# Whole edge tiles on one engine instead of halves on two, in a graph-attention kernel

## The diff under test

Before, in pairs 1 to 7 and in three of four later pairs the first tile's edges are made by VectorE and the second tile's by ScalarE; in every fourth pair from 8 on VectorE makes both with one instruction. After it, pair 1 stays shared, and every other pair's edges are one instruction over 2048 columns on one engine: ScalarE has pairs 2, 4, 6, 9, 12, 14, 17, 20, 22, 25, 28 and 30, VectorE all others. The waits of the loads and of the masks count each engine's own instructions.

```diff
-        def on_scalar(p):
-
-            if p < EARLY_PAIRS:
-                return p > 0
-            return p % 4 > 0
+        ALL_ON_VECTOR = (0, 3, 5, 7, 8, 10, 11, 13, 15, 16, 18, 19, 21, 23, 24, 26, 27, 29, 31)
+        ALL_ON_SCALAR = (2, 4, 6, 9, 12, 14, 17, 20, 22, 25, 28, 30)
 
         def act_edges_before(p):
 
-            return sum(on_scalar(n) for n in range(p))
+            return sum(n not in ALL_ON_VECTOR for n in range(p))
+
+        def dve_edges_before(p):
+
+            return sum(n not in ALL_ON_SCALAR for n in range(p))
...
-                        sp.wait_ge(edge_done, p - ADJ_RING + 1)
+                        sp.wait_ge(edge_done, dve_edges_before(p - ADJ_RING + 1))
...
             def shared_edges(p):
 
                 edges_room(act, p)
-                nc.scalar.activation(edge8[:, p % SIGN_RING, R:PAIR * R], adj_ring[:, p % ADJ_RING, R:PAIR * R], ACT.Sign,
+                cols = slice(0 if p in ALL_ON_SCALAR else R, PAIR * R)
+                nc.scalar.activation(edge8[:, p % SIGN_RING, cols], adj_ring[:, p % ADJ_RING, cols], ACT.Sign,
                                      scale=-1.0).then_inc(act_edge_done, 1)
...
-                if on_scalar(p):
+                if p not in ALL_ON_VECTOR:
                     shared_edges(p)
...
             def edges(p):
+                if p in ALL_ON_SCALAR:
+                    return
                 edges_room(dve, p)
-                cols = slice(0, R if on_scalar(p) else PAIR * R)
+                cols = slice(0, PAIR * R if p in ALL_ON_VECTOR else R)
...
-                    dve.wait_ge(edge_done, p + 1)
-                    if on_scalar(p):
+                    if p not in ALL_ON_SCALAR:
+                        dve.wait_ge(edge_done, dve_edges_before(p + 1))
+                    if p not in ALL_ON_VECTOR:
                         dve.wait_ge(act_edge_done, act_edges_before(p + 1))
```

## What the kernel has to compute

```python
def gat(x, adj, W, b_W, a_vec, b_a):          # x: 8192 x 128 f32, adj: 8192 x 8192 int32 (0 or 1)
    h = x @ W.T + b_W
    a1, a2 = a_vec[:128], a_vec[128:]
    e = (h @ a1)[:, None] + (h @ a2)[None, :] + b_a[0]
    e = where(e > 0, e, 0.2 * e)
    scores = where(adj > 0, e, -9e15)
    return softmax(scores, axis=1) @ h
out = layernorm(x + gat(x, adj, W, b_W, a_vec, b_a), axis=-1)
```

## Baseline

| what | value |
| --- | --- |
| time, three runs | median 152.26 us (151.91 to 152.4) |
| the profiled execution's own time | 151.72 us |
| its span, slowest core (core 1) | 149.9 us |
| spans of the 8 cores | 148.4 to 149.9 us |
| busy share: TensorE / VectorE / ScalarE | 91% / 90% / 84% |
| ScalarE, half of a pair's edges (L376), 128x1024, x25 | 1044 ns each |
| ScalarE, one sign tile (L358), 128x1024, x63 | 1137 ns each |
| ScalarE, scaled from PSUM (L424), 128x258, x8 | 478 ns each |
| idle TensorE ahead of L531, ended by a VectorE mask (L745) | 3.3 us in 5 waits, longest 1.8 us |

### Profiler output for the unedited kernel

The page is one execution under the profiler, slowest core; times in us unless marked ns, Lnnn a source line. Parts: engine busy times, 40 slices in busy tenths (PEclk is TensorE's granted clock), DMA queues, the critical chain, the costliest instruction groups (busy, mean ns, idle before and its releaser), DMA issues.

```text
span 149.9 us, 4194 instructions; the slowest of 8 cores (148.4 to 149.9 us)
## 1 busy us (share of the span) xinstructions
PE 136.2 (91%) x1612; PEld 124.4 (83%) x1612; DVE 134.8 (90%) x369; ACT 126.0 (84%) x167; POOL 11.1 (7%) x25
## 2 busy tenths in 40 slices
PE   4997999979998699999999999999999999999720
PEld 1886899978887699899999999999999999999610
DVE  6659799999999999999999999999999896499970
ACT  3377999879987999999997999999999997257740
POOL 2000302002020002000300040030000000000000
PEclk9999599999999999999999999999999999999985
DMA  5899999999999999999999999999999600001111
GB/s 89 132 310 394 318 300 326 327 349 314 349 335 351 348 332 332 329 343 356 292 328 358 345 334 341 332 330 339 312 335 365 232 13 0 4 2 35 35 48 24
DMA packets 7507, 38.76 MB, mean 259 GB/s; under 512 B 832, under 2 KB 2112, under 8 KB 3520
## 3 DMA queue, kind: packets, MB, share of 16 engines
q1 hardware_dynamic: 7488, 38.51, 77.9%
HBM read 37.98 MB, written 0.52 MB: 257 GB/s over the span
## 4 chain that ended last, share of the span: by engine, by line
PE 45%; DVE 20%; issue 3%; ACT 1%; DVEq 0%; ACTq 0%
PE psum L533 23%; PE psum L531 22%; DVE masks L740 2%; DVE edge L735 2%; DVE high L853 2%; DVE masks L745 2%; DVE scrap L654 2%; DVE y L874 2%; DVE num L860 2%; DVE prod L680 2%; DVE stats L879 1%; DVE parts L703 1%; DVE mv L889 1%; DVE rden L865 1%; DVE mv L884 0%
## 5 line engine op out<-in xcount | busy, mean ns | idle before, releaser
L531 PE MATMUL psum<-parts,masks 128*128 128x258 f16 x512 | 119.8, 275 | 4.2 <-DVE masks L745 3.3
L533 PE MATMUL psum<-parts,masks 128*128 128x129 f16 x1024 | 119.9, 223 | 0.0
L533 PEld LDWEIGHTS psum<-parts,masks 128*128 128x128 fp8e4 x1024 | 100.6, 98 | 7.2
L358 ACT ACTIVATE sign<-s_row,s_neg 128x1024 int8<-128x1024 f32 x63 | 68.6, 1137 | 0.0
L531 PEld LDWEIGHTS psum<-parts,masks 128*128 128x128 fp8e4 x512 | 50.8, 99 | 6.0 <-DVE masks L745 3.6
L376 ACT ACTIVATE edge<-adj_ring 128x1024 int8<-128x1024 int32 x25 | 26.1, 1044 | 1.5 <-DMA adj_ring<-adj_t 1.5
L740 DVE SCALAR_TENSOR_TENSOR masks<-edge,sign 128x512 uint32<-128x512 uint32 (+1 forms) x33 | 22.4, 678 | 2.8 <-ACT edge L376 2.3
L735 DVE TENSOR_SCALAR edge<-adj_ring 128x1024 uint8<-128x1024 int32 (+1 forms) x31 | 24.7, 795 | 0.0
L745 DVE SCALAR_TENSOR_TENSOR masks<-edge,masks 128x512 uint32<-128x512 uint32 (+1 forms) x33 | 22.3, 675 | 0.3
L680 DVE TENSOR_TENSOR prod<-x_all,vk 128x1032 f32<-128x1032 f32 (+1 forms) x17 | 19.8, 1169 | 0.1
L703 DVE SCALAR_TENSOR_TENSOR parts<-prod,parts 128x1032 f16<-128x1032 f32 (+1 forms) x17 | 19.8, 1166 | 0.0
(11 more groups left out here) (87 smaller groups left out, 68.6 us busy)
## 6 DMA issues: line engine op xcount, KB each, us to landing
adj_ring<-adj_t SPq DMA_DIRECT2D x31, 1024.0 KB, 24.6
x_all<-x_groups SPq DMA_DIRECT2D x7, 516.0 KB, 25.9
adj_ring<-adj_t SPq DMA_DIRECT2D x2, 512.0 KB, 8.8
x_all<-x_groups SPq DMA_DIRECT2D x2, 258.0 KB, 4.5
out<-o SPq DMA_DIRECT2D x8, 64.0 KB, 1.6
par<-params SPq DMA_DIRECT2D x1, 128.0 KB, 23.2
par<-params SPq DMA_DIRECT2D x1, 66.0 KB, 2.0
```

The source lines that it names most:

```text
L358: nc.scalar.activation(sign[:, p % SIGN_RING, k * R:(k + 1) * R], s1_row[:], ACT.Sign, bias=s2_neg[:, t:t + 1], scale=-1.0).then_inc(sign_ ...
L531: nc.tensor.matmul(acc_pos(b), mask(0), part(0, 0, PARTS), start=(t == 0), stop=(t == TILES - 1), skip_group_check=True)
L533: last = nc.tensor.matmul(acc_neg(b), mask(1), part(1, lo, lo + DA), start=False, stop=(t == TILES - 1 and lo > 0), skip_group_check=True)
```

## A guess before measuring

VectorE's chain of waits was taken to bound the kernel until TensorE is full at 61.5 us. Lags of +1.3 us by pair 8 and about +2 at pair 10 leave TensorE 1.5 to 2 late: 153.8 us, 152.2 to 154.9.

## Timing with the edit

Change in run time: +1.3%.

| | before | after |
| --- | --- | --- |
| time, median | 152.08 us (4 runs beside those of after) | 153.9 us (153.68 to 154.22, 4 runs) |
| ratio to before | | 1.0129, 95% interval 1.0105 to 1.0154 |
| span, slowest core | 149.9 us (core 1) | 151.9 us (core 0) |
| spans of the 8 cores, median | 149.1 us | 150.9 us |
| busy TensorE / VectorE / ScalarE | 136.2 / 134.8 / 126.0 us | 135.9 / 134.7 / 124.6 us |

A forecast was written before the change was run, and what follows sets the result against it.

The forecast's parts named there:

- Only what happens before about 62 us reaches the end: TensorE, full from pair 11's mask at 61.5 us: only changes to VectorE's order before about 62 us reach the end.
- VectorE's bare sum over pairs 2 to 7: VectorE's edges: 0.69 us removed per ScalarE pair, 1.23 instead of 0.69 per VectorE pair; saves about 0.7 us.
- Pair 2 waits because its transfer lands late: ScalarE's whole edges can't begin before 19.55 us and end at 21.3, where VectorE would be ready at 20.4.
- pair 6 because ScalarE waited for VectorE's scores first: ScalarE waits for scores at 34.0 us; its edges end near 39.5, moving the mask from 38.83 to near 39.6.
- step 3: ScalarE's whole edge instruction: estimated 1.8 us from 0.48 for 258 elements and 1.04 for 1024, 0.75 more than a half.
- Pairs 9 to 11 add about 0.7 us: Pair 9 on ScalarE, 10 and 11 whole on VectorE: pair 10's second mask about 2 us late.
- TensorE is 1.5 to 2 us late in the end: Pair 12 on ScalarE gives back 1.0 us, but TensorE is already late by 1.5 to 2 us.
- The way to the other side: If ScalarE's edges of pairs 2 and 6 are in time, VectorE keeps 0.7 us: 151.6 us; faster by over 0.3% had 0.15.

## Review

### Why the prediction was right

The forecast was 153.8 us, 8 times in 10 between 152.2 and 154.9, with a chance of 0.74 for slower by over 0.3%; 153.9 us was measured against 152.08 us, ratio 1.0129 (1.0105 to 1.0154). The number is closer than its working: 1.5 us over the 152.26 us of the page before were forecast, and the ratio gives 2.0. The main cause of the loss is that VectorE waits for ScalarE's whole edge tiles in pairs 2, 4 and 6, so that leaving these pairs to ScalarE gives back little, while the whole tiles that VectorE makes itself in pairs 3, 5 and 7 stay in its chain. (A pair is two tiles of 128 columns of the adjacency matrix; for each pair VectorE makes a first and a second mask out of the edge bytes, which TensorE waits for.) With ScalarE's three early instructions cut to half their length (half of the edges left out) and VectorE's work left as in the change, the ratio fell from 1.0129 to 1.0031.

1. *Only what happens before about 62 us reaches the end, since TensorE is full from there on.* Right. With the new split from pair 12 on alone the kernel took 151.64 us beside 151.85 of before, ratio 0.9994 (0.9965 to 1.0024), and in the changed kernel TensorE has its last wait for a mask between 59.3 and 61.1 us on every core. That 18 of the last 20 pairs have their edges made differently is of no account.

2. *VectorE's bare sum over pairs 2 to 7 is 0.7 us less.* The sum doesn't follow from the terms given with it: three halves of 0.69 us less three times 0.54 us (1.23 instead of 0.69) is 0.45 us. It comes to 0.7 us when the gap between an edge instruction and the mask behind it is counted: from the start of the one to the start of the other it is 0.78 us with a half (38.05 to 38.83 on core 1 before) and 1.33 us with a whole tile (24.42 to 25.75 on core 1 after). Neither was of use. Where VectorE did not have to wait for ScalarE's long tiles, it was 0.33 us ahead of the kernel before at pair 8; where it had to, it was 1.61 us behind.

3. *A whole tile takes ScalarE 1.8 us, 0.75 more than a half.* Here the prediction was a little short: the 12 instructions take 1895 ns on average, 0.85 us more than the 1044 ns of a half. The step that failed is the slope, taken from two instructions of different kinds (258 elements from PSUM, 1024 from SBUF). The Trainium skill, page "ScalarE: Activation LUTs", section "What ACT_TABLE_LOAD costs", gives 186 ns + 0.833 ns per element for an activation with immediate scale and bias; an estimate by it for 2048 elements is 1892 ns, and the trace agrees with 1895.

4. *Pair 2 waits because its transfer lands late, pair 6 because ScalarE waited for VectorE's scores first.* Right for pair 6, and mostly for pair 2. At pair 6 VectorE waits 0.78 or 0.79 us on every core; on core 1 ScalarE starts its factors at 34.19 us, after a wait of 1.67 us for the scores, its signs at 35.54 and its edges at 37.62. That wait is just what the half and the gap behind it took before. At pair 2 VectorE waits 0.81 to 2.50 us; on six of the eight cores ScalarE had waited for the transfer (0.18 to 1.74 us; on core 1 for 1.23 us, with an end near 21.0 us), but on the other two it had not, and VectorE waited 0.81 us all the same. By the median of the cores VectorE's first masks come 0.35, 0.49, 1.09 and 1.61 us late at pairs 2, 4, 6 and 8, where 0.2, 0.2, 0.8 and 1.3 had been forecast. Step by step, the lag grows by 0.55, 0.55 and 0.53 us at pairs 3, 5 and 7, which VectorE makes whole; at pairs 4 and 6, where a half of VectorE's is gone, 0.41 us and nothing come back. The longer tile of step 3 makes each wait about 0.1 us longer; where the rest of the difference comes from is not shown. With the early pairs alone in the new split the kernel took 153.19 us, ratio 1.0100 (1.0071 to 1.0130), which is 1.5 us of the 2.0.

5. *Pairs 9 to 11 add about 0.7 us: with pair 10's edges and then pair 11's whole on VectorE, the second mask of pair 10 comes about 2 us late.* Right in kind and too small. That mask is 2.50 us late, 0.9 us more than at pair 8, and the next one only 1.48, since pair 12 has gone to ScalarE. What the prediction put at nothing is that VectorE waits for ScalarE's whole tile at pair 9 as well: from the second mask of pair 8 to the first of pair 9 it is 2.94 or 2.95 us on every core, and 2.59 or 2.60 in the kernel before. TensorE had to wait for pair 10's mask. With only the pairs from 8 on changed the kernel took 152.5 us, ratio 1.0042 (1.0022 to 1.0061).

6. *TensorE is 1.5 to 2 us late in the end.* Nearly right. On core 1 it comes to pair 11 at 63.58 us instead of 61.53; by the median of the cores its last matmul with a mask begins 2.25 us late, and the ratio gives 2.0 us. The spans grow less (median 149.1 to 150.9 us, core 1 only 149.9 to 150.8), since what follows that last matmul is shorter: 8.1 us on core 1 instead of 9.2. Why it is shorter is not shown.

The way to the other side that the prediction named, 151.6 us if ScalarE's tiles were in time after all, was not met, and the kernel with ScalarE's early tiles cut short shows it wouldn't quite have been reached either: VectorE then is early at pair 8, but pairs 9 to 11 lose it again and the kernel takes 152.29 us, 0.3% above before (0.1 to 0.5).

### What to carry to other kernels

One instruction over a whole tile instead of two over halves on two engines saves the fixed cost of an instruction but makes the result come later: the halves ran beside each other, 0.69 and 1.04 us, the whole one takes 1.22 or 1.90. Where the engine that uses the tiles in the end is full anyway, that is free (here from pair 12 on). Where an engine waits for just this tile, the wait can eat all that the engine saved, and it holds up what the other engine wants from it next. When a stretch is bound by the exchange between two engines, add up the chain through both in order of time, pair by pair, look for a wait at every tile that has moved (the one at pair 9 was overlooked), and find the last wait of the engine that is full afterwards. Busy sums gave the wrong sign here: VectorE's is 0.1 us and ScalarE's 1.4 us less in the slower kernel.

### What the runs showed of the hardware

Turning int32 into edge bytes, VectorE takes 692 ns for 1024 elements of each partition and 1220 for 2048, ScalarE 1044 and 1895. So each further element costs 0.52 ns on VectorE and 0.83 on ScalarE (worked out from these four), and a whole tile moved to ScalarE takes 0.68 us longer than on VectorE.

An engine that waits for another's tile begins about 0.1 us after that tile's instruction has ended (39.52 and 39.62 us at pair 6, 20.98 and 21.08 at pair 2, core 1). A short wait of this kind can stand in the profile as "issue" and not as a wait for the other engine: so it does at pair 9, on every core.

The landing of pair 2's transfer differs between cores: on core 0 ScalarE waited 1.58 us for it in the profiled execution and began at 20.75 us, on core 1 it waited 1.23 us and began at 19.07. Core 0's first mask of pair 2 came 2.50 us after VectorE was ready, at 22.76 us, and core 0 was the slowest of the eight. In the kernel with ScalarE's early tiles cut to half, one core had that landing at 20.68 us, and its mask began at 21.87: with the shorter tile 0.82 us of the same bad landing is saved.
